# Routed expert rows: weighted on the way out of PSUM and added in memory by accumulating scatters

## The chip, the cores and the metric

The kernel runs on one core of a Trainium2 chip. The metric is the device time of one execution in microseconds (us). Engines: TensorE (PE) multiplies and transposes, VectorE (DVE) and ScalarE (ACT) read PSUM and SBUF, GpSimd (POOL) works on SBUF and issues the indirect DMAs, SyncE (SP) issues plain DMAs. "The memory" is the chip's DRAM.

## The reference

x is [4, 512, 256] in float32, 2048 rows of 256. Four residual steps follow one another:

```
x = x + attention_a(layernorm(x))          # block attention with landmarks, 32 heads
x = x + ffn(layernorm(x))                  # 8 routed experts, top 2, and a shared one
x = x + attention_b(layernorm(x))          # causal over the 4 batch rows, for each position
x = x + ffn(layernorm(x))                  # the same weights again
```

The change lies in the two `ffn` steps:

```
probs = softmax(x @ wg.T);  top_w, top_idx = top_k(probs, 2);  top_w /= sum(top_w)
comb  = one_hot(top_idx) weighted by top_w                     # [rows, 8]
for e in range(8):
    h   = silu(x @ ex_gate[e].T) * (x @ ex_up[e].T)
    out = out + h @ ex_down[e].T * comb[:, e:e + 1]
return out + shared_out
```

## The kernel before

`x` lies in SBUF as [128, 16, 256] for the whole run: 16 tiles of 128 rows. `attention_a` is followed by `experts_and_attention_b`, which runs `moe(0)`, `attention_b()` and `moe(1)` on every engine, each with a program written out by hand and joined by semaphores.

One `moe(layer)` is a row of 55 tiles of 128 rows. Tiles 0 to 15 are the rows themselves through the shared expert: `add_shared` on VectorE (L2088) adds each result from PSUM to `x`. Meanwhile the router chooses two experts a row, and GpSimd scatters each normalised row twice (16 tiles, first and second choice, 32 scatters at L1743) into a table `slots_x` in memory, sorted by expert. A table row holds 256 values and, as the 257th, a number from which its destination is made (`home`; L2028 on VectorE for the first choice, L1740 on GpSimd for the second). Tiles 16 to 54 are the 39 tiles of that table. They are loaded by `act.dma_start` (L1826), two tiles ahead; its first load waits for all 32 scatters.

In the loop over tiles TensorE does, in this order: turn tile j+1, gate and up products of j (L2231), down product of j-2 (L2231 too), turn of the hidden rows of j-1 (L2327). ScalarE does `x_high(j+1)` (L1813, the place of its rows at L1819, the load of j+3), `rows_out(j-2)` (L1845: PSUM to `ysb`, two buffers), `gates(j)` (L1832), `h_high(j-1)` (L1836). GpSimd does `place_of(j+2)` (L1750) and `store(j)` (L1756): an indirect scatter of the 128 result rows of routed tile j into `slots_y`, at row 2 * token + choice. The 39 stores of a layer count on `y_out`, even and odd; nothing but the buffer `ysb` (two tiles back) waits for one of them inside the layer.

When both `y_out` are full, SyncE loads `slots_y` back in 16 pieces of 128 x 512 (L1710; the two result rows of each token side by side) into a ring `gat` of 4, and VectorE's `combine` adds them to `x`, weighted, with two `scalar_tensor_tensor` a tile (L2127). After layer 0 this is done chunk by chunk: `attention_b` works in four chunks of 4 tiles, and `combine_chunk(c)` combines 4 tiles, takes their row statistics (L1944, L1950) and stands before the products of the chunk before it (`products_qk`, L1631, shared by VectorE and GpSimd). After layer 1 all 16 tiles are combined and SyncE writes `x` out in four DMAs of 512 KB (L1714), each after its 4 tiles.

The weights of the experts are read through `stage` (L1696) by SyncE during the shared tiles of layer 0.

Of the kernel before, what the change touches and what calls it, by code (L numbers as in the profile page):

```python
# [7 lines left out]
F32 = mybir.dt.float32  # L8
# [46 lines left out]
def constants():  # L55
# [72 lines left out]
def build(nc, x_d, const_d, table_d, wa_d, pq_d, ba_d, ra_d, wb_d, pb_d, wg_d, we_d, out_d):  # L128
    with ExitStack() as ctx:
# [9 lines left out]
        slots_x = nc.dram_tensor("slots_x", (2 * SLOTS, D + 1), F32, kind="Internal").ap()  # L139
        slots_y = nc.dram_tensor("slots_y", (SLOTS + 2 * NT * P, D), F32, kind="Internal").ap()  # L140
        banks = [ctx.enter_context(nc.psum_tensor(f"bank{i}", [P, 512], F32)) for i in range(8)]
        attention_a(nc, x, st6, cst, mean, rstd, banks, x_d, const_d, table_d, wa_d, pq_d, ba_d, ra_d, slots_x, ol_s)
        experts_and_attention_b(nc, x, st6, cst, banks, wb_d, pb_d, wg_d, we_d, rows_s, slots_x, slots_y, out_d)
# [48 lines left out]
def attention_a(nc, x, st6, cst, mean, rstd, bank, x_d, const_d, table_d, wa_d, pq_d, ba_d, ra_d, slots_x, ol_s):  # L192

    with ExitStack() as ctx:
# [53 lines left out]
        zero = arena[:, 5120:5120 + D + 1]  # L248
# [89 lines left out]
        def _(sp):  # L338
# [53 lines left out]
            def fill(i):  # L392
                if i == 0:
                    sp.wait_ge(x_in, 1)
                n = 2 * ROUTED // FILLS
                sp.dma_start(slots_x.rearrange("(j p) d -> p j d", p=P)[:, i * n:(i + 1) * n, :],
                             zero.unsqueeze(1).broadcast_to([P, n, D + 1])).then_inc(x_in, 16)
# [1129 lines left out]
def experts_and_attention_b(nc, x, st6, cst, bank, wb_d, pb_d, wg_d, we_d, rows_s, slots_x, slots_y, out_d):  # L1527
# [6 lines left out]
    with ExitStack() as ctx:  # L1534
# [3 lines left out]
        def sem(name):  # L1538
# [13 lines left out]
        xn = sb("xnb", [P, NT, D + 1])  # L1552
# [19 lines left out]
        xs = sb("xs", [P, 2, D + 1])  # L1572
# [12 lines left out]
        RING = 4  # L1585
        gat = sb("gat", [P, RING, 2 * D])

        d_stage = [sem(f"d_stage{m}") for m in range(3)]
        y_out = [sem("y_out_even"), sem("y_out_odd")]
        g_in = [sem(f"g_in{r}") for r in range(RING)]  # L1590
# [9 lines left out]
         combined) = [sem(n) for n in (  # L1600
             "xs_t xh_ready xl_ready gu sg_ready h_ready h_t hTh_ready hTl_ready by_ps by_ready "
             "combined").split()]
# [61 lines left out]
        def _(sp):  # L1664
# [6 lines left out]
            rows_y = slots_y[SLOTS:SLOTS + 2 * NT * P, :].rearrange("(t p k) d -> t p (k d)", p=P, k=2)  # L1671
            we_v = we_d.rearrange("e m p n -> (e m) p n")
            assert E == NT // 2
            for layer in range(2):
# [27 lines left out]

                for par in range(2):
                    sp.wait_ge(y_out[par], (layer + 1) * 16 * STORED[par])
                for n in range(NT):
                    if n >= RING:
                        sp.wait_ge(combined, layer * NT + n - RING + 1)
                    elif layer:
                        sp.wait_ge(combined, NT)
                    sp.dma_start(gat[:, n % RING, :], rows_y[tile_b(n) if layer == 0 else n]).then_inc(g_in[n % RING], 16)  # L1710
            out_v = out_d.rearrange("b (t p) d -> b p t d", p=P)
            for b in range(B):
                sp.wait_ge(combined, NT + (b + 1) * T)
                sp.dma_start(out_v[b], x[:, b * T:(b + 1) * T, :]).then_inc(done, 16)  # L1714
# [4 lines left out]
        def _(pool):  # L1719
# [7 lines left out]
            for layer in range(2):  # L1727
                for e in range(2, NW):
# [18 lines left out]
                def place_of(j):  # L1747

                    pool.wait_ge(placed, layer * ROUTED + j + 1)
# [35 lines left out]
        def _(act):  # L1785
# [17 lines left out]
            def moe(layer):  # L1803
# [6 lines left out]
                def x_high(j, par, routed=False, placing=False):  # L1810
# [4 lines left out]
                    if isinstance(j, int) and j >= NT or placing:  # L1815
# [4 lines left out]
                        act.wait_ge(placed, layer * ROUTED + j - NT + 1)  # L1820
# [18 lines left out]
                def rows_out(j, par, nth):  # L1839
# [5 lines left out]
                    act.activation(ysb[:, par, :], bank[Y][:, 0:D], ACT.Copy).then_inc(y_ready, 1)  # L1845
# [623 lines left out]
```

## Time and profile before

| | |
|---|---|
| median of 3 runs | 1193.4 us (1189.21 to 1206.6) |
| profiled execution | 1206.46 us, its span 1204.7 us |
| TensorE busy | 83% of the span |
| VectorE busy | 52% |
| ScalarE busy | 36% |
| GpSimd busy | 30% |
| mean granted TensorE clock | 0.86 of full speed |

The span is the time from the first to the last instruction of the core; the remaining 1.8 us of the profiled execution lie around it. That execution is at the slow end of the three runs. Busy shares are averages over stages that differ, so the rows below are from single stages.

### The profile page before, as it was taken

How to read it: one execution, taken by the hardware profiler on the slowest of the kernel's cores; microseconds unless marked ns; L12 is line 12 of the kernel's file. 1: busy time of each engine (PE TensorE's matmuls, PEld its weight loads, DVE VectorE, ACT ScalarE, POOL GpSimd, SP SyncE). 2: the span in 40 equal slices, each digit the busy share in tenths (PEclk: the TensorE clock that was granted, in tenths of full speed). 3: DMA queues.
4: the chain of work that ended last, by engine and by line, in shares of the span. 5: the costliest groups of instructions: out<-in, count | busy, mean ns of one | idle time of the engine just before them, and what ended most of it. 6: DMA issues, size and time to landing. Idle time of an engine off the chain costs nothing.

```text
span 1204.7 us, 22551 instructions
## 1 busy us (share of the span) xinstructions
PE 1001.6 (83%) x7580; PEld 656.1 (54%) x7637; DVE 625.4 (52%) x1452; ACT 429.2 (36%) x918; POOL 357.7 (30%) x397
## 2 busy tenths in 40 slices
PE   5588887898989887758899999656768999999980
PEld 3245455555564547434566666434665656666650
DVE  3466456747563536867733333278865543333334
ACT  3355445444434322312233333222223323333330
POOL 5476544112120011077122222212110642222220
PEclk8699888869785855888999999768778999999995
DMA  6377322001000006356211111121001321111217
GB/s 231 61 206 220 115 75 80 12 22 32 6 24 1 1 1 206 130 175 202 88 53 61 57 57 60 51 81 36 31 22 48 114 83 45 61 57 57 61 35 218
DMA packets 66265, 95.67 MB, mean 79 GB/s; under 512 B 8536, under 2 KB 50648, under 8 KB 66072
## 3 DMA queue, kind: packets, MB, share of 16 engines
q1 hardware_dynamic: 44120, 62.20, 17.1%
q0 software_dynamic: 6816, 18.65, 4.4%
q10 hardware_dynamic: 15264, 13.94, 4.2%
q8 instruction: 42, 0.69, 0.2%
q14 instruction: 23, 0.19, 0.1%
HBM read 47.24 MB, written 36.77 MB: 70 GB/s over the span
## 4 chain that ended last, share of the span: by engine, by line
PE 25%; issue 14%; DVE 8%; POOL 7%; DMA 4%; ACT 1%; SPq 1%; DVEq 0%; POOLq 0%; ACTq 0%
PE bank L2231 22%; POOL slots_y L1756 3%; POOL slots_x L1743 3%; PE bank L2327 2%; DMA gat<-slots_y 2%; DMA stage<-in_we 1%; PE bank L2288 1%; DVE work L1631 1%; DVE wh L2044 1%; DVE wl L2050 1%; DVE xnb L1966 1%; POOL place_i L1750 1%; DVE x L2127 1%; DVE st L1944 1%; PE bank L2241 1%
## 5 line engine op out<-in xcount | busy, mean ns | idle before, releaser
L2073 DVE TENSOR_TENSOR work<-bank,work 128x512 f32<-128x512 f32 x110 | 75.9, 690 | 256.4 <-ACT work L1832 256.2
L2231 PE MATMUL bank<-wl,xh 128*128 (+1 forms) x438 | 169.4, 387 | 3.8 <-issue 1.2
L1756 POOL DMA_INDIRECT slots_y<-work,place_i x78 | 76.6, 982 | 271.1 <-ACT work L1845 266.3
L2231 PE MATMUL bank<-wh,xh 128*128 (+1 forms) x386 | 149.4, 387 | 0.1
L2231 PE MATMUL bank<-wh,xl 128*128 (+1 forms) x440 | 133.0, 384 | 0.0
L2231 PE MATMUL bank<-wh,hTh 128*128 (+1 forms) x440 | 121.1, 275 | 9.6 <-DVE hTl L2077 9.6
L2231 PE MATMUL bank<-wh,hTl 128*128 (+1 forms) x440 | 121.3, 276 | 0.0
L2231 PE MATMUL bank<-wl,hTh 128*128 (+1 forms) x440 | 121.1, 275 | 0.0
L1845 ACT ACTIVATE work<-bank 128x256 f32<-128x256 f32 x78 | 29.9, 383 | 223.4 <-PE bank L2231 212.1
L1832 ACT ACTIVATE work<-bank 128x512 f32<-128x512 f32 x110 | 65.3, 594 | 78.6 <-PE bank L2231 74.8
L1743 POOL DMA_INDIRECT slots_x<-xnb,slot_i x64 | 67.2, 1050 | 78.7 <-DVE slot_i L2037 60.6
L2077 DVE TENSOR_TENSOR hTl<-bank,hTh 128x512 bf16<-128x512 f32 x110 | 75.2, 683 | 20.1 <-ACT hTh L1836 20.1
L1836 ACT ACTIVATE hTh<-bank 128x512 bf16<-128x512 f32 x110 | 66.3, 603 | 39.7 <-PE bank L2327 39.7
L2231 PEld LDWEIGHTS bank<-wh,xl 128*128 128x128 bf16 x440 | 43.7, 99 | 54.0 <-issue 3.8
L2288 PE MATMUL bank<-cst,xs 128*128 128x128 f32 x220 | 44.2, 284 | 29.0 <-DVE xl L2067 28.9
L2327 PE MATMUL bank<-cst,work 128*128 128x128 f32 x440 | 67.0, 275 | 0.0
L2231 PEld LDWEIGHTS bank<-wl,xh 128*128 128x128 bf16 x440 | 43.8, 100 | 41.9 <-issue 3.0
L2231 PEld LDWEIGHTS bank<-wh,xh 128*128 128x128 bf16 x440 | 43.8, 99 | 41.0 <-issue 3.8
L550 POOL TENSOR_TENSOR v<-v,arena 128x128 f32<-128x128 f32 x32 | 14.5, 454 | 161.1 <-DVE arena L1091 151.7
L924 DVE TENSOR_REDUCE nm<-bank 128x8 f32<-128x512 f32 x64 | 43.4, 685 | 36.1 <-PE bank L1157 35.9
L506 POOL TENSOR_SCALAR kd<-ks,cst 104x1024 bf16<-104x1024 bf16 x16 | 46.3, 2896 | 51.1 <-PE bank L1157 25.6
L2231 PEld LDWEIGHTS bank<-wh,hTh 128*128 128x128 bf16 x440 | 43.4, 99 | 27.7 <-issue 8.2
(251 smaller groups left out, 1979.1 us busy)
## 6 DMA issues: line engine op xcount, KB each, us to landing
stage<-in_we SPq DMA_DIRECT2D x27, 512.0 KB, 4.5
slots_x<-arena SPq DMA_DIRECT2D x13, 771.0 KB, 7.0
xs<-slots_x ACTq DMA_DIRECT2D x78, 128.5 KB, 2.1
gat<-slots_y SPq DMA_DIRECT2D x32, 256.0 KB, 3.1
arena<-wraw SPq DMA_DIRECT2D x32, 128.0 KB, 2.3
rows_s<-xnb SPq DMA_DIRECT2D x32, 128.0 KB, 2.8
xs<-rows_s ACTq DMA_DIRECT2D x28, 128.0 KB, 2.4
qs<-arena SPq DMA_DIRECT2D x48, 64.0 KB, 2.0
```

Source lines behind the costliest of these rows:

```text
L506: pool.tensor_scalar(kd[0:ROWS, tt % KD, :, :, 3, :], ks[0:ROWS, :, t * P:(t + 1) * P].rearrange("p c (b s) -> p c b s", b=2), hm[0:ROWS, ...
L924: dve.tensor_reduce(nm[:, tt % 2, 8 * g:8 * g + 8], bank[SB[u % 2]][:, :].rearrange("p (h k) -> p h k", h=8), AX.X, ALU.max, negate=True). ...
L1743: pool.indirect_dma_start(slots_x, bass.IndirectOffsetOnAxis(ap=slot_i[:, k, t:t + 1], axis=0), xn[:, t, :], None).then_inc(scattered, 16)
L1756: pool.indirect_dma_start(slots_y, bass.IndirectOffsetOnAxis(ap=place_i[:, j:j + 1], axis=0), ysb[:, j % 2, :], None).then_inc(y_out[j % 2 ...
L1832: act.activation(sg[:, par, :], bank[G[par]][:, :], ACT.Silu).then_inc(sg_ready, 1)
L1836: act.activation(hTh[:, par, :, :].rearrange("p c t -> p (c t)"), bank[HT][:, :], ACT.Copy).then_inc(hTh_ready, 1)
L1845: act.activation(ysb[:, par, :], bank[Y][:, 0:D], ACT.Copy).then_inc(y_ready, 1)
L2073: dve.tensor_tensor(hh[:, par, :], bank[U[par]][:, :], sg[:, par, :], ALU.mult).then_inc(h_ready, 1)
L2077: dve.tensor_tensor(hTl[:, par, :, :].rearrange("p c t -> p (c t)"), bank[HT][:, :], hTh[:, par, :, :].rearrange("p c t -> p (c t)"), ALU. ...
L2231: return pe.matmul(out, lhs, rhs, start=start, stop=stop, skip_group_check=True)
L2288: ins = pe.transpose(bank[X][:, k * P:(k + 1) * P], xs[:, par, k * P:(k + 1) * P], ident)
L2327: ins = pe.transpose(bank[HT][:, c * P:(c + 1) * P], hh[:, par, c * P:(c + 1) * P], ident)
```

## The change

For both layers there is a table `sums[layer]` in memory, 2048 token rows and behind them 39 * 128 rows for empty slots. Once `add_shared` has done a tile of `x`, SyncE stores that tile there (16 stores of 128 KB a layer, after its loads of weights). A row of `slots_x` carries a 258th value, its weight; the shift by one column is done by one more copy on VectorE and one on GpSimd. `x_high` copies that weight to a column of `wrow` (a ring of 4) by one more ScalarE instruction, `rows_out` gives it as the scale of its copy out of PSUM, and the scatter becomes one that adds to the destination. As two rows of one token may lie in two tiles, each scatter waits for the one before it. `combine`, the ring `gat` and its 32 loads go. After layer 0 `x` is read back from the table in four loads of 512 KB; after layer 1 the four output DMAs copy from the table to `out_d`, memory to memory. ScalarE's loop has four tiles in its body where it had two, so that the column of `wrow` is a constant.

```diff
-    home = SLOTS + 2.0 * (np.arange(NT)[None, :] * P + p[:, None])
-    tab["home"] = np.concatenate([home, home + 1], 1)
-    tab["slot"] = np.arange(ROUTED)[None, :] * P + p[:, None]
+    tab["home"] = np.arange(NT)[None, :] * P + p[:, None] - float(NT * P)
+    tab["slot"] = NT * P + np.arange(ROUTED)[None, :] * P + p[:, None]
...
+                for j in range(NT):
+                    sp.wait_ge(shared_added, layer * NT + j + 1)
+                    sp.dma_start(tokens[layer][j], x[:, j, :]).then_inc(x_out, 16)
                 for par in range(2):
                     sp.wait_ge(y_out[par], (layer + 1) * 16 * STORED[par])
-                for n in range(NT):
-                    if n >= RING:
-                        sp.wait_ge(combined, layer * NT + n - RING + 1)
-                    elif layer:
-                        sp.wait_ge(combined, NT)
-                    sp.dma_start(gat[:, n % RING, :], rows_y[tile_b(n) if layer == 0 else n]).then_inc(g_in[n % RING], 16)
-            out_v = out_d.rearrange("b (t p) d -> b p t d", p=P)
+                if first:
+                    for c in range(T):
+                        sp.dma_start(x[:, c:NT:T, :], tokens[0][c:NT:T].rearrange("s p d -> p s d"))\
+                          .then_inc(x_back[c], 16)
             for b in range(B):
-                sp.wait_ge(combined, NT + (b + 1) * T)
-                sp.dma_start(out_v[b], x[:, b * T:(b + 1) * T, :]).then_inc(done, 16)
+                sp.dma_start(out_d[b], sums[1][b * L:(b + 1) * L, :]).then_inc(done, 16)
...
                         if i == NT:
                             pool.wait_ge(scattered, layer * 32 * NT + 16 * NT)
-                            pool.tensor_tensor(xn[:, :, D], const(cst, "home")[:, NT:2 * NT], slot_f[:, 1, :],
+                            pool.tensor_tensor(xn[:, :, D], const(cst, "home"), slot_f[:, 1, :],
                                                ALU.subtract).then_inc(second, 1)
-                            pool.wait_ge(second, layer + 1)
+                            pool.tensor_copy(xn[:, :, D + 1], weight[:, 1, :]).then_inc(second, 1)
+                            pool.wait_ge(second, 2 * (layer + 1))
...
-                def store(j):
+                def add_rows(j):
                     pool.wait_ge(y_ready, layer * ROUTED + j + 1)
                     pool.wait_ge(place_ready, layer * ROUTED + j + 1)
-                    pool.indirect_dma_start(slots_y, bass.IndirectOffsetOnAxis(ap=place_i[:, j:j + 1], axis=0),
-                                            ysb[:, j % 2, :], None).then_inc(y_out[j % 2], 16)
+                    if j:
+                        pool.wait_ge(y_out[(j - 1) % 2], 16 * (layer * STORED[(j - 1) % 2] + (j - 1) // 2 + 1))
+                    pool.indirect_dma_start(sums[layer],
+                                            bass.IndirectOffsetOnAxis(ap=place_i[:, j:j + 1], axis=0),
+                                            ysb[:, j % 2, :], None, compute_op=ALU.add).then_inc(y_out[j % 2], 16)
...
                 for j in range(ROUTED):
                     if j + 2 < ROUTED:
                         place_of(j + 2)
-                    store(j)
+                    if j == 0:
+                        pool.wait_ge(x_out, (layer + 1) * 16 * NT)
+                    add_rows(j)
...
                         act.activation(place[:, par:par + 1], xs[:, par, D:D + 1], ACT.Copy).then_inc(placed, 1)
-                        act.wait_ge(placed, layer * ROUTED + j - NT + 1)
+                        if not isinstance(j, int) or j >= NT + 4 or layer:
+                            act.wait_ge(y_ready, layer * ROUTED + j - NT - 3)
+                        act.activation(wrow[:, at:at + 1], xs[:, par, D + 1:D + 2], ACT.Copy).then_inc(placed, 1)
+                        act.wait_ge(placed, 2 * (layer * ROUTED + j - NT + 1))
...
-                    act.activation(ysb[:, par, :], bank[Y][:, 0:D], ACT.Copy).then_inc(y_ready, 1)
+                    act.activation(ysb[:, par, :], bank[Y][:, 0:D], ACT.Copy,
+                                   scale=wrow[:, at:at + 1]).then_inc(y_ready, 1)
...
-                step(dve.tensor_tensor(xn[:, :, D], const(cst, "home")[:, 0:NT], slot_f[:, 0, :], ALU.subtract))
+                step(dve.tensor_tensor(xn[:, :, D], const(cst, "home"), slot_f[:, 0, :], ALU.subtract))
+                step(dve.tensor_copy(xn[:, :, D + 1], weight[:, 0, :]))
...
-                def combine_chunk(c):
+                def statistics(c):
+                    dve.wait_ge(x_back[c], 16)
                     for s in range(SEQ):
-                        combine(0, c * SEQ + s, tile_b(c * SEQ + s))
-                    for s in range(SEQ):
-                        dve.wait_ge(combined, c * SEQ + s + 1)
                         row_statistics(c * SEQ + s, tile_b(c * SEQ + s))
                     variances(columns(c, 0))
...
-            for t in range(NT):
-                combine(1, t, t)
```

## Rows read from the trace of the kernel before

**Rows 1.** Stages: window, its length, busy us (instructions) by engine, granted clock, DMA share, GB/s.

```profile
780.00:906.00 126.00, 81.04 (x392) 65.11 (x392) 95.42 (x286) 33.23 (x58) 23.50 (x32) 0.77 0.15 46
...
1004.00:1180.00 176.00, 167.69 (x1088) 111.42 (x1103) 60.00 (x110) 63.85 (x183) 45.35 (x75) 0.99 0.18 54
1180.00:1205.00 25.00, 0.00 (x0) 0.00 (x0) 14.91 (x32) 0.00 (x0) 0.00 (x0) 0.51 0.84 252
...
1060.00:1160.00 100.00, 99.42 (x650) 66.18 (x659) 35.48 (x67) 37.67 (x111) 25.76 (x45) 1.00 0.19 56
```

**Rows 2.** Timeline of POOL: start, duration, instruction, idle time before it and its releaser.

```profile
848.74 3.03 POOL L1631 TENSOR_TENSOR work<-stage 128x256 f32<-128x256 f32 x4 [9.37 <-PE bank L2231]
...
958.78 0.22 POOL L1740 TENSOR_TENSOR xnb<-cst,slot_f 128x16 f32<-128x16 f32 x1 [1.95 <-DMA slots_x<-xnb,slot_i]
...
1004.20 0.98 POOL L1756 DMA_INDIRECT slots_y<-work,place_i  x1 [8.11 <-ACT work L1845]
...
1059.09 0.98 POOL L1756 DMA_INDIRECT slots_y<-work,place_i  x1 [3.34 <-ACT work L1845]
...
1163.81 0.98 POOL L1756 DMA_INDIRECT slots_y<-work,place_i  x1 [3.34 <-ACT work L1845]
...
1173.09 0.96 POOL L1756 DMA_INDIRECT slots_y<-work,place_i  x1 [4.00 <-ACT work L1845]
1176.93 0.96 POOL L1756 DMA_INDIRECT slots_y<-work,place_i  x1 [2.89 <-ACT work L1845]
```

**Rows 3.** DMA issues by kind: count, size, median us from issue to landing.

```profile
xs<-slots_x ACTq DMA_DIRECT2D x78, 128.5 KB, 2.1
gat<-slots_y SPq DMA_DIRECT2D x32, 256.0 KB, 3.1
...
rows_s<-xnb SPq DMA_DIRECT2D x32, 128.0 KB, 2.8
...
out<-x SPq DMA_DIRECT2D x4, 512.0 KB, 4.9
...
slots_y<-work,place_i POOLq DMA_INDIRECT x78, 2.4
```

**Rows 4.** Timeline of SP at the end of the run.

```profile
1179.36 16.28 SPq L1710 DMA_DIRECT2D gat<-slots_y  x16
1195.69 4.53 SPq L1714 DMA_DIRECT2D out<-x  x4
```

**Rows 5.** The chain of waits, in order of time: start, duration, what.

```profile
777.38 2.40 DMA slots_y<-work,place_i
...
786.91 1.33 DVE st L1944 x4
...
978.27 2.74 DMA slots_x<-xnb,slot_i
```

**Rows 6.** Timeline of DVE in attention_b.

```profile
799.23 4.21 DVE L1631 TENSOR_TENSOR work<-stage 128x256 f32<-128x256 f32 x6 [2.78 <-ACT stage L1896]
...
817.61 3.74 DVE L2127 SCALAR_TENSOR_TENSOR x<-gat,weight,x 128x256 f32<-128x256 f32 x8
...
824.01 4.23 DVE L1631 TENSOR_TENSOR work<-stage 128x256 f32<-128x256 f32 x6 [0.65 <-PE bank L2231]
...
844.55 3.75 DVE L2127 SCALAR_TENSOR_TENSOR x<-gat,weight,x 128x256 f32<-128x256 f32 x8
...
850.78 2.62 DVE L1631 TENSOR_TENSOR work<-stage 128x256 f32<-128x256 f32 x6
```

**Rows 7.** Single lines: duration ns min/median/max, first and last start us.

```profile
L1819 ACT ACTIVATE place<-xs x78: 194/224/226, 585.7 to 1160.1; 128x1 int32<-128x1 f32 x78
...
L2088 DVE TENSOR_TENSOR x<-bank,x x32: 407/424/426, 501.9 to 999.0; 128x256 f32 x24, 128x256 f32<-128x256 f32 x8
...
L1696 SPq DMA_DIRECT2D stage<-in_we x24: 332/333/382, 474.9 to 577.7; - x24
```

**Rows 8.** Timeline of ACT in the routed tiles of layer 1.

```profile
1163.15 0.38 ACT L1845 ACTIVATE work<-bank 128x256 f32<-128x256 f32 x1 [2.83 <-issue]
```

More of the change, by code:

```diff
@@ L1524, in _, with experts_and_attention_b @@
                 jobs(n)
-def experts_and_attention_b(nc, x, st6, cst, bank, wb_d, pb_d, wg_d, we_d, rows_s, slots_x, slots_y, out_d):
+def experts_and_attention_b(nc, x, st6, cst, bank, wb_d, pb_d, wg_d, we_d, rows_s, slots_x, sums, out_d):
     with ExitStack() as ctx:
@@ L1584, in experts_and_attention_b @@
         hTl = sb("hTl", [P, 2, FC, P], BF16)
-        RING = 4
-        gat = sb("gat", [P, RING, 2 * D])
         d_stage = [sem(f"d_stage{m}") for m in range(3)]
         y_out = [sem("y_out_even"), sem("y_out_odd")]
-        g_in = [sem(f"g_in{r}") for r in range(RING)]
+        x_back = [sem(f"x_back{c}") for c in range(T)]
         PER = ((TILES + 1) // 2, TILES // 2)
@@ L1599, in experts_and_attention_b @@
         (xs_t, xh_ready, xl_ready, gu, sg_ready, h_ready, h_t, hTh_ready, hTl_ready, y_ps, y_ready,
[L1600 removed]
+         x_out) = [sem(n) for n in (
              "xs_t xh_ready xl_ready gu sg_ready h_ready h_t hTh_ready hTl_ready by_ps by_ready "
[L1602 removed]
+             "x_out").split()]
         b_mul2, b_prob = sem("b_mul2"), sem("b_prob")
@@ L1670, in _ @@
             shared_rows = rows_s.rearrange("(j p) d -> j p d", p=P)
-            rows_y = slots_y[SLOTS:SLOTS + 2 * NT * P, :].rearrange("(t p k) d -> t p (k d)", p=P, k=2)
+            tokens = [sums[layer][0:NT * P, :].rearrange("(t p) d -> t p d", p=P) for layer in range(2)]
             we_v = we_d.rearrange("e m p n -> (e m) p n")
@@ L1808, in moe, with x_high @@
                 n0 = layer * TILES
-                def x_high(j, par, routed=False, placing=False):
+                def x_high(j, par, routed=False, placing=False, at=0):
                     act.wait_ge(xs_t, n0 + j + 1)
@@ L1837, in h_high, with rows_out @@
                                    ACT.Copy).then_inc(hTh_ready, 1)
-                def rows_out(j, par, nth):
+                def rows_out(j, par, nth, at):
                     act.wait_ge(y_ps, n0 + j + 1)
@@ L1854, in moe, with pair_of_tiles @@
                 h_high(0, 0)
-                def pair_of_tiles(i, out, routed=True):
+                def pair_of_tiles(i, out, routed=True, quad=0):
                     for par in range(2):
                         j = 2 * i + par
-                        x_high(j + 1, 1 - par, isinstance(i, int) and j + 3 >= NT or routed, placing=out)
+                        x_high(j + 1, 1 - par, isinstance(i, int) and j + 3 >= NT or routed, placing=out,
+                               at=(2 * quad + par + 1) % 4)
                         if out:
-                            rows_out(j - 2, par, i - 1 - NT // 2)
+                            rows_out(j - 2, par, i - 1 - NT // 2, (2 * quad + par + 2) % 4)
                         gates(j, par)
@@ L1868, in moe @@
                 for i in (NT // 2 - 1, NT // 2):
-                    pair_of_tiles(i, False)
-                pair_of_tiles(NT // 2 + 1, True)
-                with act.Fori(NT // 2 + 2, TILES // 2 - 1) as i:
-                    pair_of_tiles(i, True)
-                pair_of_tiles(TILES // 2 - 1, True)
+                    pair_of_tiles(i, False, quad=i % 2)
+                pair_of_tiles(NT // 2 + 1, True, quad=1)
+                with act.Fori(NT // 4 + 1, TILES // 4) as q:
+                    pair_of_tiles(2 * q, True, quad=0)
+                    pair_of_tiles(2 * q + 1, True, quad=1)
+                pair_of_tiles(TILES // 2 - 1, True, quad=0)
                 j, last = TILES - 1, ROUTED // 2
-                rows_out(j - 2, 0, last - 1)
+                rows_out(j - 2, 0, last - 1, (j - 2) % 4)
                 gates(j, 0)
                 h_high(j - 1, 1)
-                rows_out(j - 1, 1, last - 1)
+                rows_out(j - 1, 1, last - 1, (j - 1) % 4)
                 h_high(j, 0)
-                rows_out(j, 0, last)
+                rows_out(j, 0, last, j % 4)
             def attention_b():
@@ L2121, in moe @@
                 h_low(j, 0)
-            def combine(layer, n, t):
-                dve.wait_ge(g_in[n % RING], 16 * (layer * (NT // RING) + n // RING + 1))
-                for k in range(2):
-                    ins = dve.scalar_tensor_tensor(x[:, t, :], gat[:, n % RING, k * D:(k + 1) * D], weight[:, k, t:t + 1],
-                                                   x[:, t, :], ALU.mult, ALU.add)
-                    if k == 0:
-                        step(ins)
-                ins.then_inc(combined, 1)
             def attention_b():
@@ L2202, in output_onto_x @@
                     variances(columns(c, 1))
-                combine_chunk(0)
+                statistics(0)
                 normalised(columns(0, 0), chunk_tiles(0), 1)
@@ L2207, in attention_b @@
                     if c + 1 < T:
-                        combine_chunk(c + 1)
+                        statistics(c + 1)
                     products_qk(c)
```

17 lines of the change are left out of this document (9 added, 8 removed).

## The prediction

> **What bounds the kernel now.** I read four views, in this order. First the busy times by stage: in the routed tiles of layer 1, TensorE is busy 99.42 of 100 us at the full granted clock, while VectorE has 35 and ScalarE 38 [rows 1]. So the 39 routed tiles of a layer are TensorE's, and nothing that this change takes from or gives to another engine counts there, unless it grows to a whole tile time. That time is read from GpSimd's timeline: 23 stores between the two at 1059.09 and 1163.81 give 104.72 / 23 = 4.55 us a tile [rows 2]. Second, the end: after 1180 TensorE does nothing, VectorE works 14.9 of 25 us and the DMA engines are 84% busy at 252 GB/s [rows 1]; this is the read-back and the combination. Third, the chain of waits at the layer's boundary: last store, its landing, reads, combination, statistics [rows 5]. Fourth, VectorE's timeline in the attention between, where the granted clock is 0.77 of full (so neither level all the time) and VectorE is busy 95 of 126 us [rows 1, 6].
>
> **The end of layer 1.** The last store starts at 1176.93 [rows 2] and, like all of them, lands 2.4 us later [rows 3], at 1179.35. From there to the end of the span, 1204.7, are 25.35 us: 16 reads issued over 16.3 us behind a ring of four, and four outputs, the last a 4.9 us transfer after the last combination [rows 3, 4]. The change leaves: last accumulating scatter, then four copies of 512 KB from memory to memory, all issued at once. No row shows such a copy. 2.10 MB at the 252 GB/s that the reads and outputs here ran at [rows 1] are 8.3 us, and a 128 KB load takes 2.1 us [rows 3], which I take as the part that doesn't shrink: 10.4 us. Lower bound: 252 / 0.84 = 300 GB/s, 7.0 us, and 1.5 of start and finish: 8.5. Upper bound: each byte costs a read and a write of the memory and counts twice: 16.6 + 2.1 = 18.7. I take 10.4, since the engines' transfers read on one side and write on the other already. With e for what an accumulating scatter takes longer than a plain one, the gain is 25.35 - 10.4 - e.
>
> In the Trainium skill, "DMA: Bandwidth & Descriptors", section "Anatomy of one DMA — SWDGE (gpsimd) path", a DMA costs about 2.0 us plus its bytes over 436 GB/s. By that 2.10 MB would be copied in an estimated 6.8 us, and the whole would come out some 3.6 us faster than my sum; the 512 KB output would take 3.2 us, where the row shows 4.9 [rows 3], so I go by the rows.
>
> **What e is.** No accumulating DMA is in this trace. Lower bound 0: the additional read overlaps the rest wholly. Upper bound from rows: the destination rows are first read as one load of 128 KB, 2.1 us [rows 3], and then written as in a plain scatter: e = 2.1, landing after 4.5. Both share the issue and the finish, so I take about half, e = 1.0, a landing after 3.4 us. An end beyond that, a second whole scatter (e = 2.4), I keep for the slower rival.
>
> **The new wait in the routed tiles.** Each of 76 scatters (38 a layer) now waits for its forerunner's landing. What is queued behind it on GpSimd is `place_of` of three tiles on, for which ScalarE's `x_high` waits; this has another tile time of room. Waking GpSimd after a DMA I put at 0.2 us. So the chain of scatters runs at 2.4 + e + 0.2 us a tile beside TensorE's 4.55 and is hidden while e is under 1.95. At e = 1.0 its cost is nothing, with 0.95 us of cover left; also at the end, where two scatters are 3.84 us apart [rows 2] against 3.6. Without cover each microsecond costs 76 us.
>
> **The other additions in that stage.** A [128, 1] ScalarE copy is 0.22 us [rows 7] and stands, with its wait, where ScalarE is idle for 2.83 us before `rows_out` [rows 8]; its load runs two tiles ahead and lands in 2.1 us [rows 3]. The copy with a scale from a column I leave at 0.38 us [rows 8]; at most as long as a place copy more, and hidden by the same idle time except after the last tile. The doubled loop body on ScalarE: the same work, 0. The 16 stores of `x`: in layer 1 the last `add_shared` starts at 999.0 [rows 7], ends 0.42 later, the store lands 2.8 us after issue [rows 3], about 1002.3, and the first scatter is due at 1004.20 [rows 2]: 1.9 us of cover. In layer 0 SyncE is free after 577.7 [rows 7], when the last weights are only being loaded, and issues the pile of stores of the finished tiles in a few us; the first scatter waits for the down product of tile 16, which needs those weights and comes behind the products of two more tiles. Both are 0; if they came late, it would cost once a layer a few us at most, as a two-buffer `ysb` first absorbs it. The longer table rows (258 for 257 values) are 0.4% of the bytes.
>
> **The start of the routed tiles.** Here GpSimd is on the chain: ScalarE's first load waits for the landing of the last of 32 scatters [rows 5]. One more small VectorE copy before them and one more GpSimd instruction in the middle, like the 0.22 us one there [rows 2], add 0.4 us in layer 1, and between 0 and 0.4 in layer 0, where weight loads interleave: +0.6 in all.
>
> **The boundary to attention.** Now: landing at 777.38 + 2.40 = 779.78, statistics of the first chunk done at 786.91 + 1.33 = 788.24 [rows 5]. After: 779.78 + e + 4.9 (a 512 KB transfer [rows 3]) + 1.4 for four statistics = 787.1 at e = 1. Gain 1.1; between 2.9 (e = 0, a load of 4.1) and a loss of 1.1 (e = 2.1, a load of 6.0).
>
> **Inside attention** three combinations of 3.75 us go, 11.2 us of VectorE, and nearly all of it is no gain. The one of chunk 1 lies ahead of 2.78 us of idle time [rows 6]. That of chunk 2 ends at 821.35, and the products at 824.01 wait for TensorE anyhow; what is late next is the same TensorE bank [rows 6]. That of chunk 3 (844.55) delays the products of 850.78, which GpSimd begins at 848.74 on TensorE's signal [rows 2, 6]: at most 2.0 us; but VectorE's six take 2.62 us there and 4.23 where GpSimd works beside them [rows 6], so they would end at about 853.0 instead of 853.4. Gain 0.4, between 0 and 2.0.
>
> **The sum**, at e = 1: -(25.35 - 10.4 - 1.0) - 1.1 - 0.4 + 0.6 = -13.95 - 0.9 = -14.9 us. From the profiled 1206.46: 1191.6, a ratio of 0.9877. The profiled execution stands 1.1% above the median of the runs, 1193.4; on that median the ratio gives **1178.7**. What this kernel's measurement can tell from no change is about 2%, 24 us, so this is within it.
>
> **Rivals.**
>
> Slower: the accumulating scatter is as long as two plain ones end to end, 2 * 2.41 = 4.82 us, and the chain on GpSimd becomes the bound, at 5.02 for 4.55 us a tile: 0.47 * 76 = 36 us, and 1.4 us more at both ends: -14.9 + 36 + 2.8 = +24, ratio 1.020, 1217. It decides from 4.35 us of landing on and ends level with before at 4.53; at 5.3 it would be 1254. For it: the destination must be read before it is written, and the plain landing already uses 2.4 of 4.35 us. Against: a 128 KB load from this memory takes only 2.1 us, issue and finish included [rows 3].
>
> Loaded latency: the extra read comes at e = 2.0, near the upper bound of the rows. The cycle is 4.6 us for 4.55: +4, and +2 at the ends, so -8.9: 1185. The Trainium skill, "DMA: Bandwidth & Descriptors", section "Latency and other measured facts", has 0.2 us on average and 2 us at high load for an access of this memory. The 0.18 share of the DMA engines in this stage [rows 1] speaks for the low figure.
>
> The work is only moved: the copy out takes 18.7 us and the read-back is as slow as the gathers were: 1188. For it: the DMA engines are at 84% in the tail [rows 1]. Against: the bytes of the tail fall from 6.3 to 2.1 MB. Here too belongs that the DMA doesn't do what is written, such as a copy spread over few of the 16 engines.
>
> **How the numbers follow.** Forecast (hidden scatters, tail of 8.5 to 14) 0.59; moved work 0.11; loaded latency 0.08; slower 0.22. The best case, e = 0 and all lower bounds, is -(25.35 - 8.5) - 2.9 - 2.0 + 0.4 = -21.4, 1172; the lowest of the runs before stands 0.4% below their median, so 1168. The forecast's own range is 1170 to 1190. For 8 in 10 the range must reach into the slower case: up to 1235, a landing of 5.05 us. Faster by over 2% (below 1169.5) needs the best case and luck: 0.11. Slower by over 2% (above 1217) is the upper part of the slower rival, whose sizes are open upward: 0.20. Within: 0.69.
>
> **What the profile after would show.** The landing of the accumulating scatters: 3.4 us, and the time between two scatters 4.55 with ScalarE's copy out of PSUM, not a DMA, as what GpSimd waits for. From the last landing to the end 10.4 us. No VectorE work in the tail. In attention the same waits for TensorE. TensorE still 99% busy from 1060 to 1160. The prediction is wrong if GpSimd waits for `sums` and TensorE's tile grows beyond 4.55, or if the copies to the output take a time nearer to 19 us.

## The result, and the profile after

The changed kernel takes 1189.84 us in the median of 20 runs (1181.56 to 1221.45), the kernel before 1201.02 us in the median of its 20 (1189.21 to 1222.13). The ratio is 0.9923, interval 0.9896 to 0.9949: faster by 0.8%, within the 2% that were called no change. That is about 9.3 us; forecast were 14.9 (ratio 0.9877). The ratio leaves out slow executions, those more than 1.5% above the fastest of their kernel, so it is not the quotient of the two medians. The direction and the tail came as written; about 6 of the 15 us are missing, and the experiments below look for them.

The profiled execution took 1187.25 us (span 1185.4). Its 19 us less than the first profile of before are not the change's: the first attention, which the edit doesn't touch apart from 3 KB more of zeroes in each fill of the table, ended at 446.9 us instead of 456.9, and over twelve profiles of nine kernels it ended between 443 and 479. So I compare stretches. The page's lines for the scatter, ScalarE's copy and the place (line, engine, operation, tiles, count | busy, mean ns | idle before, releaser), and above them the queue of the indirect DMAs:

```profile
q0 software_dynamic: 14304, 18.69, 9.6%
...
L1756 POOL DMA_INDIRECT sums<-work,place_i x78 | 121.5, 1557 | 231.9 <-DMA sums<-work,place_i 201.6
...
L1851 ACT ACTIVATE work<-bank,wrow 128x256 f32<-128x256 f32 x78 | 37.0, 475 | 210.1 <-PE bank L2227 199.4
...
L1748 POOL TENSOR_TENSOR place_i<-place,slot_tab 128x1 int32<-128x1 int32 x78 | 55.3, 708 | 29.3 <-ACT place L1822 21.3
```

GpSimd's instruction takes 1.56 us where the plain one took 0.98 [rows 2], and what it waits for is now mostly the forerunner, 201.6 of 231.9 us. Two more views of the same kernel: its DMA issues (count, KB, median us to landing), and stages (window, length, busy by engine, granted clock, DMA share, GB/s):

```profile
sums<-x SPq DMA_DIRECT2D x32, 128.0 KB, 2.3
...
x<-sums SPq DMA_DIRECT2D x4, 512.0 KB, 5.3
out<-sums SPq DMA_DIRECT2D x4, 512.0 KB, 5.5
...
sums<-work,place_i POOLq DMA_INDIRECT x78, 3.8
```

```profile
1172.00:1185.40 13.40, 0.00 (x0) 0.00 (x0) 0.00 (x0) 0.00 (x0) 1.55 (x1) 0.57 0.55 166
1060.00:1160.00 100.00, 100.00 (x656) 65.61 (x654) 35.33 (x65) 41.48 (x129) 39.35 (x46) 1.00 0.35 54
```

The landing (the time from a DMA's issue until its semaphore tells that the data has arrived) is 3.8 us, not 3.4 (before 2.4 [rows 3]). TensorE is still busy the whole of 1060 to 1160, beside a DMA share of 0.35 where rows 1 had 0.18: the DMA engines are busy twice as long (with a plain scatter and all else kept, as in the first experiment below, the share is 0.18) and TensorE shows no idle time for it. Now the chain of waits at the end of layer 1 (start, duration, what):

```profile
1158.68 3.78 DMA sums<-work,place_i
1162.46 0.02 issue
1162.48 0.04 POOLq L1755
1162.53 0.69 issue
1163.22 3.61 DMA sums<-work,place_i
1166.83 0.02 issue
1166.85 0.04 POOLq L1755
1166.89 0.69 issue
1167.59 3.68 DMA sums<-work,place_i
```

This is the reading that matters most. From landing to the next scatter's start are 0.75 us, of which 0.69 stand behind the wait at L1755; I had put 0.2 on it. So a link of this chain is 3.8 + 0.75 = 4.55 us, exactly a tile. The chain keeps up with TensorE but makes good a delay only very slowly: in layer 1 of this profile a scatter started 2.56 us after ScalarE's copy at tile 10 (from 0), and 25 tiles later it was still 1.69. And the last tiles of a layer come faster than 4.55 us. ScalarE's last copies of layer 0, and GpSimd's scatters for them:

```profile
758.67 0.47 ACT L1851 ACTIVATE work<-bank,wrow 128x256 f32<-128x256 f32 x1 [2.84 <-PE bank L2227]
762.68 0.47 ACT L1851 ACTIVATE work<-bank,wrow 128x256 f32<-128x256 f32 x1 [2.57 <-PE bank L2227]
766.21 0.47 ACT L1851 ACTIVATE work<-bank,wrow 128x256 f32<-128x256 f32 x1 [2.49 <-PE bank L2227]
```

```profile
760.58 1.56 POOL L1756 DMA_INDIRECT sums<-work,place_i  x1 [2.67 <-DMA sums<-work,place_i]
765.18 1.56 POOL L1756 DMA_INDIRECT sums<-work,place_i  x1 [3.04 <-DMA sums<-work,place_i]
769.71 1.55 POOL L1756 DMA_INDIRECT sums<-work,place_i  x1 [2.97 <-DMA sums<-work,place_i]
```

The copies are 4.01 and 3.53 us apart, the scatters 4.60 and 4.53, so the lag behind the copy's end grows from 1.44 to 3.03 us. SyncE's timeline of the tail shows that the copies themselves are as short as forecast:

```profile
1175.79 2.48 SPq L1711 DMA_DIRECT2D out<-sums  x4
```

From the last landing, 1175.77, to the end of the span are 9.7 us (forecast 10.4; before 25.3). Inside attention, VectorE's timeline has what [rows 6] led to expect, waits for TensorE in the place of the combinations:

```profile
776.93 1.40 DVE L1953 BATCH_NORM_STATS2 st<-x 128x6 f32<-128x256 f32 x4 [12.49 <-DMA x<-sums]
...
814.14 4.25 DVE L1629 TENSOR_TENSOR work<-stage 128x256 f32<-128x256 f32 x6 [4.32 <-PE bank L2227]
...
838.85 4.25 DVE L1629 TENSOR_TENSOR work<-stage 128x256 f32<-128x256 f32 x6 [2.05 <-PE bank L2227]
```

Stretches in us, each from the instruction starts and landings of one profile. "First tiles" begins with the second part (its first ScalarE instruction; for layer 1, its first gate) and ends at ScalarE's first routed copy; "tiles" are the 38 intervals from there to ScalarE's copy of tile 54 out of PSUM, the "last copy"; "last copy to landing" is the end of a layer, what the scatters add behind that copy; "attention" runs from that landing to the first gate of layer 1.

| kernel | first tiles | tiles, layer 0 | last copy to landing | attention | first tiles, layer 1 | tiles, layer 1 | last copy to landing | tail | whole |
|---|---|---|---|---|---|---|---|---|---|
| before | 146.6 | 173.2 | 3.1 | 138.4 | 85.4 | 172.7 | 3.1 | 25.3 | 747.7 |
| before, second profile | 146.1 | 171.1 | 3.1 | 137.7 | 85.4 | 172.7 | 3.1 | 24.2 | 743.3 |
| changed | 147.2 | 172.1 | 6.9 | 135.1 | 87.8 | 173.6 | 6.1 | 9.7 | 738.6 |
| changed, second profile | 148.0 | 172.2 | 7.5 | 137.2 | 85.6 | 172.0 | 9.0 | 9.1 | 740.5 |

The "tiles" columns hold stretches near their ends in which the granted clock was at its lower level (1.2 of 2.4 GHz): 6.1 us in the first profile of before in layer 0, 3.4 us in layer 1 of both profiles of before and of the changed kernel's first. The first 33 intervals of each layer lie wholly at the upper level. They took 150.3 and 150.3 us in layer 0 before and 151.1 and 151.3 changed, 150.5 and 150.6 by 151.3 and 151.2 in layer 1: about 0.02 us more a tile, 1.5 us in both layers.

### The profile page after: what moved, and what is told of

The parts are those of the page before. It is cut to its first block, busy times and chain, and to the rows that moved or that the text cites. A ratio compares the mean times of both kernels' runs of the same rounds, so it can differ in the third digit from the quotient of the medians.

```text
span 1185.4 us, 22693 instructions
## 1 busy us (share of the span) xinstructions
PE 994.8 (84%) x7636; PEld 649.1 (55%) x7637; DVE 592.1 (50%) x1390; ACT 443.8 (37%) x996; POOL 405.7 (34%) x399
## 3 DMA queue, kind: packets, MB, share of 16 engines
q0 software_dynamic: 14304, 18.69, 9.6%
## 4 chain that ended last, share of the span: by engine, by line
DMA 27%; PE 13%; DVE 8%; issue 7%; POOL 5%; ACT 1%; SPq 1%; POOLq 0%; DVEq 0%; ACTq 0%
DMA sums<-work,place_i 23%; PE bank L2227 11%; POOL slots_x L1741 4%; DMA stage<-in_we 1%; DVE work L1629 1%; DMA slots_x<-xnb,slot_i 1%; DVE xnb L1975 1%; PE bank L2323 1%; PE bank L2237 1%; DVE wl L2060 1%; DVE st L1953 1%; DVE wh L2054 1%; POOL wl L1720 1%; PE bank L2284 1%; SPq L1677 0%
## 5 line engine op out<-in xcount | busy, mean ns | idle before, releaser
L1756 POOL DMA_INDIRECT sums<-work,place_i x78 | 121.5, 1557 | 231.9 <-DMA sums<-work,place_i 201.6
L2227 PE MATMUL bank<-wh,xh 128*128 (+1 forms) x440 | 171.3, 389 | 0.5 <-issue 0.4
L1851 ACT ACTIVATE work<-bank,wrow 128x256 f32<-128x256 f32 x78 | 37.0, 475 | 210.1 <-PE bank L2227 199.4
L1748 POOL TENSOR_TENSOR place_i<-place,slot_tab 128x1 int32<-128x1 int32 x78 | 55.3, 708 | 29.3 <-ACT place L1822 21.3
```

The lines of the kernel that those rows point to most:

```text
L1748: pool.tensor_tensor(place_i[:, j:j + 1], place[:, j % 2:j % 2 + 1], slot_tab[:, j:j + 1], ALU.add).then_inc(place_ready, 1)
L1756: pool.indirect_dma_start(sums[layer], bass.IndirectOffsetOnAxis(ap=place_i[:, j:j + 1], axis=0), ysb[:, j % 2, :], None, compute_op=ALU.a ...
L2227: return pe.matmul(out, lhs, rhs, start=start, stop=stop, skip_group_check=True)
```

## The experiments

The theory: what is missing lies at the two layer ends, where the accumulating scatter is later than forecast. Rivals: the routed tiles pay through the doubled DMA share; or the waiting is free and only the transfer's length counts.

**Plain scatter, all waits kept.** The routed rows overwrite the table, so the sums are left out.

```diff
-  ysb[:, j % 2, :], None, compute_op=ALU.add).then_inc(y_out[j % 2], 16)
+  ysb[:, j % 2, :], None).then_inc(y_out[j % 2], 16)
```

> The changed kernel with a plain scatter in place of the accumulating one, all its waits kept; the routed results overwrite rows instead of being added. Theory (what was missing of the gain lies in the two layer ends): the landing falls from 3.8 to 2.4 us, the start of a scatter after ScalarE's copy from 0.75 to 0.28 us and the lag at the last tiles to nothing, so that the stretch from the last copy out of PSUM to the last landing is about 3.2 us instead of 6.9 (layer 0) and 6.1 (layer 1); routed tiles stay at 4.55 us. Together about 6.6 us less than the changed kernel: a ratio to the kernel before of about 0.987. Rival (the accumulation slows the routed tiles themselves through its doubled DMA share): the 38 tile times of a layer fall by 1 us or more each layer as well, ratio 0.985 or less. Rival (the ends are not where it went): no change, 0.992.

Ratio 0.9848 (0.9789 to 0.9907). The landing is 2.4 us and last copy to landing 3.15 us at both ends, 3.8 and 3.0 less than in the changed kernel; tiles 171.8 and 172.1 us, attention 135.0, tail 8.9. Two rows of GpSimd's timeline:

```profile
1100.89 0.98 POOL L1756 DMA_INDIRECT sums<-work,place_i  x1 [3.35 <-ACT work L1851]
1101.91 0.20 POOL L1748 TENSOR_TENSOR place_i<-place,slot_tab 128x1 int32<-128x1 int32 x1
1105.52 0.99 POOL L1756 DMA_INDIRECT sums<-work,place_i  x1 [3.41 <-ACT work L1851]
```

These are two starts 4.63 us apart. Although the forerunner's wait is still there, ScalarE's copy releases the scatter again. So the wait alone costs nothing; the accumulation costs about 7 us at the ends. The tiles of layer 1 take 172.1 us here and 172.0 in the changed kernel's second profile: they don't pay for the accumulation. The ratio lies 0.0075 below the changed kernel's, 9 us, but with an interval of plus or minus 8; by the ratio alone the first rival (0.985 or less) would fit as well, and it is the tile times that speak against it. The first 33 intervals took 150.8 and 151.2 us here, so most of the 0.02 us a tile stays with a plain scatter too.

**Two tables.** Odd tiles go to a table of their own, which is left out of the result, so only the forerunner but one must have landed.

```diff
-  if j:
-      pool.wait_ge(y_out[(j - 1) % 2], 16 * (layer * STORED[(j - 1) % 2] + (j - 1) // 2 + 1))
-  pool.indirect_dma_start(sums[layer],
+  if j > 1:
+      pool.wait_ge(y_out[j % 2], 16 * (layer * STORED[j % 2] + j // 2))
+  pool.indirect_dma_start(sums[layer + 2 * (j % 2)],
```

> The changed kernel with odd tiles accumulated into a table of their own, which is left out of the result, so that no scatter waits for its forerunner, only for the one before that. Theory (the new wait lags only at the end of a layer): landing stays 3.8 us, the lag of a scatter behind ScalarE's copy is 0.75 us on all tiles instead of growing to 3.0 and 1.9 at the last, so 2.3 and 1.1 us less at the ends, 3.4 in all: ratio 0.989 to 0.990. Rival (the wait was free, the price is in the accumulation alone): ratio as the changed kernel, 0.992. Rival (scatters that overlap slow each other): landing over 4.5 us and nothing gained.

Ratio 0.9878 (0.9802 to 0.9953). The interval is too wide to part the theory from the rival of 0.992; the profile decides. Last copy to landing 4.5 us at both ends. Both readings that I had offered for the landing were wrong: its median rose to 4.3 us, and yet 2.5 and 1.7 us were gained at the ends, where it is 3.7. Overlap isn't the reason: only one of the 76 scatters started before its forerunner had landed (by 0.4 us, the last of all, which landed after 3.7). What goes with the long landings is the load of table rows: the 64 scatters that have one issued 1.0 to 1.4 us behind them land after 4.3 us in the median, the 10 at the ends of the layers, which have none near, after 3.7. In the changed kernel the loads come at other times beside the scatter, and the landing is 3.8. That the load is the cause is not shown. The load behind the first of the scatters below:

```profile
1101.29 0.34 ACTq L1832 DMA_DIRECT2D xs<-slots_x  x1
```

The lag behind ScalarE's copy is 0.28 us, not 0.75, on 75 of the 78:

```profile
1099.97 1.55 POOL L1756 DMA_INDIRECT sums<-work,place_i  x1 [2.77 <-ACT work L1851]
1100.99 0.75 POOL L1748 TENSOR_TENSOR place_i<-place,slot_tab 128x1 int32<-128x1 int32 x1
1104.57 1.55 POOL L1756 DMA_INDIRECT sums<-work,place_i  x1 [2.82 <-ACT work L1851]
```

So 0.75 us is not the accumulating instruction's own. It belongs to a wait: the wait for `y_ready` stands first of the three in the code and is carried by the DMA instruction; the wait for the forerunner is a separate instruction ahead of it (the POOLq L1755 of the chain above). If the carried wait comes last, the start follows in 0.28 us; if the separate one does, in 0.75. What the engine does in the 0.47 us between isn't shown. The same shows at tile 0 of the changed kernel, where the carried wait is that for `x_out` and the scatter starts 0.75 us after the copy.

**Layer 0 as before, layer 1 as changed** (stores, read-back in 16 pieces and combinations for layer 0; in layer 1 the two column copies are folded into one operation on each engine).

> Layer 0 as in the kernel before (plain stores, 16 reads back, combination on VectorE), layer 1 as changed, the two extra column copies folded into one operation each. Theory: layer 0's part of the change cost 3.9 us at its end and 0.6 at its start and gave 3.3 at the boundary, 1.1 of the other sign in the tiles; so this is equal to the changed kernel to 1.5 us faster: ratio 0.991 to 0.992, and the end of layer 0 is 3.1 us again. Rival (the boundary gain is more than that): slower than the changed kernel by 2 us or more, 0.994.

Ratio 0.9909 (0.9867 to 0.995), as the changed kernel. Layer 0's end is 3.1 us again and attention 137.7; together 140.7, where the changed kernel has 142.0 and 144.6. So layer 0's half of the change gave nothing; in these profiles it cost 1.3 and 3.9 us. Layer 1 shows a stretch that hadn't been seen before: the fifth tile's scatter landed after 5.2 us, and on all 34 tiles behind it the chain stayed 3.7 to 4.9 us behind and never caught up, until ScalarE itself had to wait for a buffer. GpSimd's last rows, and ScalarE's:

```profile
1168.62 1.56 POOL L1774 DMA_INDIRECT sums<-work,place_i  x1 [2.92 <-ACT work L1872]
1172.96 1.55 POOL L1774 DMA_INDIRECT sums<-work,place_i  x1 [2.77 <-DMA sums<-work,place_i]
```

```profile
1167.95 0.47 ACT L1872 ACTIVATE work<-bank,wrow 128x256 f32<-128x256 f32 x1 [3.52 <-DMA sums<-work,place_i]
```

The last copy ends at 1168.42, its scatter starts 4.5 us later.

**Columns in one operation, copies out from two queues.** Destination and weight are the two columns of one subtraction, on VectorE and on GpSimd; ScalarE issues two of the four output copies (1 and 3), once both `y_out` are full.

```diff
-  pool.tensor_tensor(xn[:, :, D], const(cst, "home"), slot_f[:, 1, :], ALU.subtract).then_inc(second, 1)
-  pool.tensor_copy(xn[:, :, D + 1], weight[:, 1, :]).then_inc(second, 1)
+  pool.tensor_tensor(xn[:, :, D:D + 2], homes[:, :, :], slotw[:, 1, :, :], ALU.subtract).then_inc(second, 1)
...
-  for b in range(B):
+  for b in range(0, B, 2):
```

> The changed kernel with the destination and weight columns of the table rows made by one operation on VectorE and one on GpSimd, and the four output copies issued half by SyncE and half by ScalarE. Theory: 0.2 us less on each engine in both layers where the 32 scatters are on the chain, 0.4 to 0.8 in all, and in the tail issues take 1.2 instead of 2.4 us, so the end comes about 1 us sooner, 8.7 instead of 9.7 us after the last landing: ratio 0.991. Rival (the tail is the DMA engines' own, not the issue's): 9.7 us as before.

Ratio 0.9937 (0.99 to 0.9975). The parts came in the profile: first gate to first scatter of layer 1 is 18.68 us instead of 18.90, the tail 8.7. The time didn't; the layer ends, 5.5 and 8.1 us, vary by more than both edits are worth. The two queues in the tail:

```profile
1183.49 1.22 SPq L1713 DMA_DIRECT2D out<-sums  x2
```

```profile
1183.50 1.49 ACTq L1937 DMA_DIRECT2D out<-sums  x2
```

**The changed kernel again**, on the chip of the next three runs.

> The changed kernel once more, beside the next three on the same chip. If the missing gain lies at the layer ends, its profile again shows landings of 3.8 us and, at the last tile of a layer, a scatter that starts 2 to 5 us after ScalarE's copy (the lag found so far: 3.0, 1.9, 1.9, 4.4, 5.0 us at five layer ends). Ratio to the kernel before 0.990 to 0.995.

Ratio 0.9942 (0.9904 to 0.9979). Lags at the last tile 3.3 and 4.7 us, ends 7.5 and 9.0.

**The forerunner's wait first.** One edit; the order in which three waits are written.

```diff
+  if j:
+      pool.wait_ge(y_out[(j - 1) % 2], 16 * (layer * STORED[(j - 1) % 2] + (j - 1) // 2 + 1))
   pool.wait_ge(y_ready, layer * ROUTED + j + 1)
   pool.wait_ge(place_ready, layer * ROUTED + j + 1)
-  if j:
-      pool.wait_ge(y_out[(j - 1) % 2], 16 * (layer * STORED[(j - 1) % 2] + (j - 1) // 2 + 1))
```

> The changed kernel with one edit: the wait for the forerunner's landing stands first of the three waits of a scatter, so that it is the one carried by the DMA instruction itself. Theory (a scatter released by a wait ahead of it starts 0.75 us after the event, one released by its own wait 0.28 us or less, so the chain costs 3.8 + 0.75 = 4.55 us, as long as a tile, and never catches up): the chain shortens to about 4.1 us a tile, the lag behind ScalarE's copy is about 0.75 us on most tiles and at most 1.5 us at the last ones; the last copy to last landing is 5 to 5.6 us at both ends instead of 6 to 9. Ratio 0.988 to 0.990, 2 to 4 us less than the run above. Rival (the 0.47 us are the accumulating instruction's own, wherever its waits stand): landings and lags as before, same time.

Ratio 0.9865 (0.9814 to 0.9916). ScalarE's copy, then GpSimd's scatter:

```profile
1144.20 0.47 ACT L1851 ACTIVATE work<-bank,wrow 128x256 f32<-128x256 f32 x1 [2.72 <-PE bank L2227]
```

```profile
1140.78 1.55 POOL L1756 DMA_INDIRECT sums<-work,place_i  x1 [2.77 <-DMA sums<-work,place_i]
1141.81 0.75 POOL L1748 TENSOR_TENSOR place_i<-place,slot_tab 128x1 int32<-128x1 int32 x1
1145.40 1.55 POOL L1756 DMA_INDIRECT sums<-work,place_i  x1 [2.84 <-ACT work L1851]
```

The copy ends at 1144.67 and the scatter starts 0.73 us later, and so on 66 of 78 tiles: the 0.47 us have moved to the other wait, where there is room for them. Where the forerunner's landing came last, the scatter started 0.27 to 0.29 us behind it (six tiles). A delay at tile 10 of layer 1 (2.0 us, where the changed kernel has 2.56) was made good in three tiles. Ends 5.0 and 5.4 us instead of 6.1 to 9.0. The whole stretch is 733.7 us, 4.9 and 6.8 less than in the changed kernel's two profiles. The rival, that the 0.47 us are the instruction's own, is out.

**All three edits.**

> All three edits: the forerunner's wait first, both columns of the table rows in one operation, output copies issued by SyncE and ScalarE. Theory: as e8, and 0.4 to 0.8 us less ahead of the routed tiles and 1.0 us less in the tail (8.7 us instead of 9.7, as e7 showed): ratio 0.987 to 0.989, faster than both kernels. Rival: the edits' sizes are lost in the runs' spread and the ratio is the changed kernel's, 0.992.

Ratio 0.9842 (0.9788 to 0.9895). Tail 8.8 us; last copy to landing 7.1 and 5.9 us. At layer 0 one scatter, the third from the last, landed only after 5.4 us, which the chain passed on. Such long landings came once each in five of the profiles (5.4, 5.4, 5.2, 4.8 and 4.7 us); why isn't explained here.

**The same with output copies in pieces of 4 KB** instead of 1 KB.

> As e10, with the output copies described in contiguous pieces of 4 KB where they had rows of 1 KB. Theory (the tail is 2.4 us of issue and 2 us of start and finish around a transfer at the rate of the DMA engines, whatever the piece): 8.7 us from the last landing to the end, as e10. Rival (the engines pay for each piece): 6.5 to 7.5 us, ratio 1 to 2 thousandths lower than e10.

Ratio 0.9863 (0.9819 to 0.9906), tail 8.86 us. This tests nothing on the size of the pieces, as the edit didn't change what the DMA engines did. The packets of the two profiles, first of the run above, then of this one:

```profile
DMA packets 73882, 93.68 MB, mean 79 GB/s; under 512 B 8600, under 2 KB 64792, under 8 KB 73624
```

```profile
DMA packets 73882, 93.68 MB, mean 77 GB/s; under 512 B 8600, under 2 KB 64792, under 8 KB 73624
```

Had 2 MB gone in pieces of 1 KB there and of 4 KB here, some 2000 packets fewer would stand under 2 KB; in both traces the output copies are 64 packets of 32 KB. So the run is one more timing of the kernel with all three edits, and its rival stays untested.

**The kernel before again**, for a second profile.

> The kernel before once more, for a second profile of it. The stretch from the start of the expert part to the end, which the first profile has at 747.7 us, should come out within 3 us of that, and the attention ahead of it, unchanged by the edit, anywhere between 443 and 480 us, as in the nine other profiles. If that stretch is 741 us or less, the differences between stretches read so far are no evidence.

The whole stretch was 743.3 us, 4.4 less than in the first profile, so I had called it steadier than it is; 2.1 us of the difference are in the last tile intervals of layer 0, where the first profile had its clock at the lower level, and 1.1 in the tail. The terms used above, 3.1 us at both ends (3.06 and 3.07 in each profile), attention 137.7 and a tail of 24.2, stood. Its tail, for [rows 4]:

```profile
1164.59 15.18 SPq L1710 DMA_DIRECT2D gat<-slots_y  x16
1179.82 4.53 SPq L1714 DMA_DIRECT2D out<-x  x4
```

**All three edits, a second time.**

> The kernel with all three edits (forerunner's wait first, both columns in one operation, output copies on two queues) a second time. Theory: lag of 0.73 us on nearly all tiles, last copy to last landing 5 to 5.9 us at both ends, 8.7 to 8.8 us of tail; the stretch from the expert part to the end about 733 us, 14 less than before; ratio 0.985 to 0.989. Rival: the first timing (0.9842) was luck and it falls back to 0.992.

Ratio 0.9859 (0.9812 to 0.9905), median 1184.08 us. Ends 5.3 and 5.4 us, tail 8.6, whole stretch 732.4. Its last scatters show the chain at its own speed, where tiles come in 4 us or less:

```profile
1165.07 1.55 POOL L1757 DMA_INDIRECT sums<-work,place_i  x1 [2.50 <-DMA sums<-work,place_i]
1169.06 1.56 POOL L1757 DMA_INDIRECT sums<-work,place_i  x1 [2.44 <-DMA sums<-work,place_i]
1173.00 1.55 POOL L1757 DMA_INDIRECT sums<-work,place_i  x1 [2.38 <-DMA sums<-work,place_i]
```

3.99 and 3.94 us apart, where the changed kernel's last three are 4.37 and 4.43. This version is 1.4% faster than the kernel before. That it beats the changed kernel (0.9923 and 0.9942) rests on four timings of kernels with the reordered wait, 0.9842 to 0.9865, taken together; three of their four intervals overlap the changed kernel's first one slightly.

## Why the prediction was right and wrong

**The failed step** is "What e is" together with "The new wait in the routed tiles". It had e = 1.0 and 0.2 us for waking GpSimd, a link of 3.6 us and 0.95 us of cover. Measured: e = 1.4 and 0.75 us, a link of 4.55 and no cover. The mechanism that I called decisive, a chain that is hidden below a tile's time, was the right one, and it sat exactly on the threshold, which is luck and not forecast: at equal clock the tiles grew by 0.02 us each, 1.5 us in all, most of it with a plain scatter too (38 intervals took 172.4 us before and 172.5 changed, in the mean of both layers and both profiles, but the stretches at the lower clock are longer in the profiles of before). What I left out is what happens to a chain with no cover at its end; I held 3.6 us against the 3.84 between the last scatters, and it was 4.55. I charged each layer end 1.0 us. Measured were 6.9 and 6.1, 7.5 and 9.0 instead of 3.1: +3.9, +3.1, +4.4 and +5.9, in the mean +4.3 each. That is 6.6 us more than charged for both. An end's 3.3 us beyond the charge are 0.3 for e (the last scatters landed after 3.7 us in the mean), 0.5 for the start, 0.1 for ScalarE's scaled copy; the rest, 1.2 to 3.9 us and 2.5 in the mean, is lag. Of that 1.0 was there three tiles before the end, carried along, and 1.5 came in the last three tiles, which follow one another in 4.3, 4.0 and 3.4 to 3.5 us where the clock is at its upper level, faster than the link of 4.55. In layer 1 of the first profile the lower clock stretched them to 4.3, 5.0 and 3.9, and only 0.2 came there: its end, 6.1 us, is the shortest of the four.

**The whole sum.** Between the mean of two profiles each, the stretch fell by 6.0 us, 745.5 to 739.5, where the timings say 9.3; what lies between is inside the spread of the profiles (4.4 us between the two of before). Against the 14.9 forecast, 8.9 are missing there: 6.6 at the ends, 2.0 in the starts, 0.6 at the boundary and in attention, 0.1 in the tiles, less 0.4 that the tail gave beyond the forecast. So the ends are the largest part, not all of it.

**The slower rival** had a chance of 0.22 and did not occur, but was near: it was to decide from a landing of 4.35 us on, and with the start as it is, it decides from 3.8.

**The tail**: forecast 10.4 us from landing to end, measured 9.7 and 9.1. With one queue six profiles have 8.9 to 9.7 us, with two queues four have 8.6 to 8.9. The estimate by the Trainium skill ("DMA: Bandwidth & Descriptors", section "Anatomy of one DMA — SWDGE (gpsimd) path"), 6.8 us, is lower than all of these; the page fits it to single DMAs that GpSimd issues, and these are four that SyncE and ScalarE issue. The gain of 14.9 us before e was 15.4 in the mean of two profiles each.

**The boundary and attention**: forecast 2.5 us of gain apart from e. From last landing to the first gate of layer 1, 138.4 and 137.7 became 135.1 and 137.2: 1.9 in the mean. Its two parts were less right than the sum, which is luck: the first chunk's statistics ended 8.5 and 8.2 us after the landing before, 5.2 and 5.5 changed, a gain of 3.0 where 2.1 were forecast, so behind them 1.1 us were lost where 0.4 were to be gained. What took them isn't known. That almost nothing of the 11.2 us of combinations would be seen is confirmed by VectorE's waits for TensorE.

**The start of the routed tiles**: forecast +0.6. For layer 1 measured +2.4 in one profile and +0.2 in the other. In the first, TensorE's idle time while ScalarE waits for the last scatter was 3.19 us where it had been 2.65, and then the granted clock was at its lower level for about 3 us; the second profile has nothing like it. Folding the copies took back 0.2 us before the scatters. For layer 0, 147.2 and 148.0 by 146.6 and 146.1: +1.3. The stretches at the lower clock differ from profile to profile there too, and I can't divide it.

**The 0s**: the stores of `x` landed in 2.3 us, the last of layer 1 started at 992.0 and the first scatter stood ready at 996.5; right. For the loads, the doubled loop body and `place_of` no longer waits showed; whether the 0.02 us a tile is theirs stays open. ScalarE's scaled copy is 0.475 us for 0.383.

**The base.** The forecast of 1178.7 us was made on a median of three runs, 1193.4; with 20 runs it is 1201.0. Of the 11 us between forecast and result, 7.5 are this.

## What to carry to other kernels

When a transfer is made to wait for its forerunner, compare the whole link (wait, dispatch, instruction, landing) with the loop's period, and charge not only the loop but its end: a chain as long as the period carries a delay to the last iterations, and where those come faster than the rest it falls further behind, with nothing left to cover it. Let the instruction itself carry the wait that holds up the chain (here the one written first), and let the waits that have room stand apart. Look in the trace whether an edit reached the hardware before reading its time: the "4 KB" run moved the same packets. Reading sums back from memory once, or copying them out there, replaces a gather and its arithmetic at a layer's end well where nothing else is running; inside a stage with other waits it gives little.

## What the runs showed of the hardware

- An accumulating scatter of 128 rows of 1 KB: GpSimd's instruction 1.56 us for 0.98, landing 3.8 for 2.4, and 144 packets for 48 (14304 packets of the queue are 64 plain scatters of 48 and 78 of 144). The DMA share of the stage went from 0.18 to 0.35, and TensorE's tile stayed at 4.55 us but for 0.02. With a 129 KB load issued 1.0 to 1.4 us behind it, it landed after 4.3 us, with none near after 3.7 (the run with two tables); a plain one landed after 2.4 either way (before).
- Which of a DMA's waits comes last is worth 0.47 us: a scatter starts 0.27 to 0.29 us after the event if its own instruction carries that wait, 0.73 to 0.76 if another ahead of it does. Shown by moving one wait.
- A [128, 1] GpSimd operation right behind the scatter takes 0.75 us in the profile beside an accumulating one and 0.20 beside a plain one.
- A copy of 2 MB from memory to memory in four DMAs takes 8.9 to 9.7 us from one queue and 8.6 to 8.9 from two, from the last scatter's landing to the end of the span; it moved as 64 packets of 32 KB.
